# First cross attention, second phase: scores in eights, and sums of exponentials kept over a whole head group

**Profiler page.** The page is one execution under the profiler, slowest core; times in us unless marked ns, Lnnn a source line. Parts: engine busy times, 40 slices in busy tenths (PEclk is TensorE's granted clock), DMA queues, the critical chain, the costliest instruction groups (busy, mean ns, idle before and its releaser), DMA issues. The chain is left out here.

```text
span 1914.3 us, 24960 instructions
## 1 busy us (share of the span) xinstructions
PE 1660.5 (87%) x8696; PEld 922.1 (48%) x8696; DVE 1297.6 (68%) x3319; ACT 1114.1 (58%) x2102; POOL 324.8 (17%) x298
## 2 busy tenths in 40 slices
PE   5899999999997999999999997774348896789797
PEld 4466666666653444444444443543116544532686
DVE  3578777777785788788788786796865525562542
ACT  3566666666666998999989994524612142125331
POOL 3424242323201000000000002531532103110000
PEclk9899999999997999999999998887578598759899
DMA  6433333333326455454454534202024302700320
GB/s 172 151 119 129 124 124 129 133 132 133 132 89 150 113 121 119 112 128 115 114 128 112 124 81 126 109 1 89 0 72 94 88 2 72 157 4 2 98 101 22
DMA packets 103601, 192.35 MB, mean 100 GB/s; under 512 B 9012, under 2 KB 13140, under 8 KB 102964
## 3 DMA queue, kind: packets, MB, share of 16 engines
q1 hardware_dynamic: 103476, 190.75, 35.2%
HBM read 123.38 MB, written 51.42 MB: 91 GB/s over the span
## 5 line engine op out<-in xcount | busy, mean ns | idle before, releaser
L526 ACT ACTIVATE mix_probs<-l0x_bank 128x512 f32<-128x512 f32 x1024 | 515.2, 632 | 55.3 <-PE l0x_bank L590 54.2
L370 DVE CUSTOM_DVE_ANT_0 cm_above<-l0x_bank,cm_above 128x256 f32<-128x256 f32 x1024 | 373.0, 421 | 126.8 <-ACT cm_above L317 126.5
L557 DVE TENSOR_TENSOR mix_halves<-mix_probs 128x1024 f32<-128x1024 f32 x256 | 308.0, 1224 | 120.4 <-ACT mix_probs L526 106.7
L317 ACT ACTIVATE cm_above<-l0x_bank 128x512 f32<-128x512 f32 x512 | 280.0, 600 | 126.8 <-PE l0x_bank L402 126.2
L590 PE MATMUL l0x_bank<-l0x_qs,mix_ks 98*128 98x512 f32 x1024 | 287.9, 417 | 8.8 <-DMA l0x_qs<-mix_nm 8.6
L590 PEld LDWEIGHTS l0x_bank<-l0x_qs,mix_ks 98*128 98x128 f32 x1024 | 181.0, 190 | 184.8 <-ACT mix_probs L526 126.2
L609 PE MATMUL l0x_bank<-mix_probs,mix_v 128*32 128x512 f32 x2048 | 254.6, 600 | 0.9 <-issue 0.9
L41 PE MATMUL l0x_bank<-cm_wv,cm_ctx 128*128 128x512 f32 x768 | 214.1, 414 | 0.0
L41 PE MATMUL l0x_bank<-cm_ctx,cm_wk 128*128 128x512 f32 x768 | 210.4, 411 | 1.4 <-DVE prep_q_lo L271 1.4
L563 DVE TENSOR_TENSOR mix_psums<-mix_halves 128x512 f32<-128x512 f32 x256 | 170.0, 685 | 0.0
L41 PEld LDWEIGHTS l0x_bank<-cm_wv,cm_ctx 128*128 128x128 f32 x768 | 135.4, 189 | 54.5 <-issue 31.4
(11 more groups left out here) (337 smaller groups left out, 1937.8 us busy)
## 6 DMA issues: line engine op xcount, KB each, us to landing
mix_ks<-ctx_keys SPq DMA_DIRECT2D x192, 256.0 KB, 4.5
ctx_keys<-cm_k_cut SPq DMA_DIRECT2D x32, 1024.0 KB, 4.3
cm_ctx_raw<-ctxT SPq DMA_DIRECT2D x32, 512.0 KB, 6.7
ctx_values<-cm_v SPq DMA_DIRECT2D x16, 1024.0 KB, 5.3
mix_v<-ctx_values SPq DMA_DIRECT2D x64, 256.0 KB, 2.7
w_raw<-L_ffn_w SPq DMA_DIRECT2D x2, 4096.0 KB, 14.4
xc_ks<-xc_cut SPq DMA_DIRECT2D x12, 256.0 KB, 5.2
xc_qs<-xc_cut SPq DMA_DIRECT2D x12, 256.0 KB, 5.1
```

What stands on the lines that cost most here:

```text
L317: nc.scalar.activation(above[n % MX_SLOTS][:], bank[:, b:b + 2, HALF:], ACT.Relu).then_inc(max_cut, 1)
L370: nc.vector.tensor_tensor_reduce(out=rest, in0=bank[:, b + j, 0:HALF], in1=rest, scale=1.0, scalar=-FAR, op0=ALU.add, op1=ALU.max, accum_o ...
L526: nc.scalar.activation(probs[n % NPROBS][:, j, t, :], bank[:, i % RING, :], ACT.Exp, scale=SCALE).then_inc(ring_read, 1)
L557: nc.vector.tensor_tensor(halves[i % 2][:], p[:, j, 0:2, :], p[:, j, 2:4, :], ALU.add).then_inc(halved, 1)
```

**Old kernel.**

| what | value |
|---|---|
| median of 3 runs | 1919.48 us (1916.22 to 1919.61) |
| profiled execution, its own time | 1916.13 us |
| its span in the trace | 1914.3 us |
| PE, DVE, ACT busy in the span | 87%, 68%, 58% |
| exponentials (L526) | 1024, 515.2 us busy |
| additions L557 and L563 | 256 and 256, 308.0 and 170.0 us busy |
| scores L590, mixing L609, add-ups L596 on PE | 287.9, 254.6 and 69.1 us busy |

**Reference program.**

```python
q, k, v = proj(query, W_q), proj(key, W_k), proj(value, W_v)   # key = value = context
scores = jnp.einsum('bhqd,bhkd->bhqk', q, k) * scale
p_attn = jax.nn.softmax(scores, axis=-1)
x = jnp.einsum('bhqk,bhkd->bhqd', p_attn, v)
return x.transpose(0, 2, 1, 3).reshape(B, S, D_MODEL) @ W_o.T
```

**Modification.** Scores, mixing and exponentials go in batches of two tiles: eight scores, then the mixing of the two tiles before. VectorE adds each tile of four heads, 2048 elements a partition, to a running total in `psums`; a total covers 16 units, which is one head group (`SPAN`). The first addition of a group takes two tiles at once, so that a group has 63. `add_up` runs once for each group. ScalarE may overwrite a `probs` tile pair as soon as that pair has been mixed and added, no longer only once its whole unit has.

```diff
-MIX_BATCHES = HPG * (KT * UNITS + 1) // RING + 2
+SPAN = 16
+BATCH = 2
@@ ScalarE
-                        if n >= NPROBS and t == 0 and j == 0:
-                            act.wait_ge(pv_full, KT * (n - NPROBS + 1))
-                            act.wait_ge(halved, HPG * (n - NPROBS + 1))
+                        if n >= NPROBS and t % BATCH == 0 and j == 0:
+                            act.wait_ge(pv_full, KT * (n - NPROBS) + t + BATCH)
+                            act.wait_ge(tile_added, KT * (n - NPROBS) + t + BATCH)
@@ VectorE
-                p = probs[n % NPROBS]
-                for j in range(HPG + 1):
-                    if j < HPG:
-                        dve.wait_ge(ring_read, TILES * n + HPG * (KT - 1) + j + 1)
-                        i = HPG * n + j
-                        if i >= 2:
-                            dve.wait_ge(dve_summed, i - 1)
-                        nc.vector.tensor_tensor(halves[i % 2][:], p[:, j, 0:2, :], p[:, j, 2:4, :], ALU.add).then_inc(halved, 1)
-                    if j > 0:
-                        i = HPG * n + j - 1
-                        if j == 1 and n >= 2:
-                            dve.wait_ge(sum_full, n - 1)
-                        dve.wait_ge(halved, i + 1)
-                        nc.vector.tensor_tensor(psums[n % 2][:, j - 1, :], halves[i % 2][:, 0, :], halves[i % 2][:, 1, :], ALU.add).then_inc(dve_summed, 1)
+                p, total, first = probs[n % NPROBS], psums[n // SPAN % 2], n % SPAN == 0
+                for t in range(1 if first else 0, KT):
+                    m = KT * n + t
+                    dve.wait_ge(ring_read, HPG * (m + 1))
+                    if first and t == 1:
+                        if n >= 2 * SPAN:
+                            dve.wait_ge(sum_full, n // SPAN - 1)
+                        nc.vector.tensor_tensor(total[:], p[:, :, 0, :], p[:, :, 1, :], ALU.add).then_inc(tile_added, 2)
+                    else:
+                        dve.wait_ge(tile_added, m)
+                        nc.vector.tensor_tensor(total[:], total[:], p[:, :, t, :], ALU.add).then_inc(tile_added, 1)
@@ TensorE
-            def add_up(n):
-                pe.wait_ge(dve_summed, HPG * (n + 1))
+            def add_up(a):
+                pe.wait_ge(tile_added, KT * SPAN * (a + 1))
                 for j in range(HPG):
-                    ins = nc.tensor.matmul(bank[DH * j:DH * j + DH, sums, :], ones_at[:, n // CHUNKS, :], psums[n % 2][:, j, :],
-                                           start=(n == 0), stop=(n == UNITS - 1))
+                    ins = nc.tensor.matmul(bank[DH * j:DH * j + DH, sums, :], ones_at[:, SPAN * a // CHUNKS, :], psums[a % 2][:, j, :],
+                                           start=(a == 0), stop=(a == UNITS // SPAN - 1))
@@
-            for b in range(MIX_BATCHES):
-                while scored < min(RING * (b + 1), TILES * UNITS):
-                    score(scored)
-                    scored += 1
-                if added < UNITS and RING * b > TILES * added + 24:
-                    add_up(added)
-                    added += 1
-                while mixed < min(RING * b // HPG - 1, KT * UNITS):
-                    mix(mixed)
-                    mixed += 1
+            for m in range(0, KT * UNITS + BATCH, BATCH):
+                if m < KT * UNITS:
+                    for i in range(HPG * m, HPG * (m + BATCH)):
+                        score(i)
+                if m >= KT * (SPAN + 1) and m % (KT * SPAN) == KT:
+                    add_up(m // (KT * SPAN) - 1)
+                if m >= BATCH:
+                    for t in range(m - BATCH, m):
+                        mix(t)
+            add_up(UNITS // SPAN - 1)
```

More of the change, by code:

```diff
@@ L467, in context_mixing @@
         psums = [s.sb(f"psums{i}", [P, HPG, TOK], F32) for i in range(2)]
-        halves = [s.sb(f"halves{i}", [P, 2, TOK], F32) for i in range(2)]
         mx = s.sb("mx", [P, KT, P], F32)
@@ L477, in context_mixing @@
         ring_full, ring_read, pv_full, pv_read = s.sem("ring_full"), s.sem("ring_read"), s.sem("pv_full"), s.sem("pv_read")
-        halved, dve_summed, sum_full, summed = s.sem("halved"), s.sem("dve_summed"), s.sem("sum_full"), s.sem("summed")
+        tile_added, sum_full, summed = s.sem("tile_added"), s.sem("sum_full"), s.sem("summed")
         SET_UP = 2 + 2 * (G - 1)
@@ L567, in _ @@
                     nc.vector.tensor_copy(O[:, g, :], bank[:, pv, :]).then_inc(pv_read, 1)
-            dve.wait_ge(sum_full, UNITS)
+            dve.wait_ge(sum_full, UNITS // SPAN)
             nc.vector.tensor_copy(L[:], bank[:, sums, :]).then_inc(summed, 1)
@@ L611, in mix @@
                 ins.then_inc(pv_full, 1)
-            scored = mixed = added = 0
-            for b in range(MIX_BATCHES):
-                while scored < min(RING * (b + 1), TILES * UNITS):
-                    score(scored)
-                    scored += 1
-                if added < UNITS and RING * b > TILES * added + 24:
-                    add_up(added)
-                    added += 1
-                while mixed < min(RING * b // HPG - 1, KT * UNITS):
-                    mix(mixed)
-                    mixed += 1
-            assert mixed == KT * UNITS and scored == TILES * UNITS
-            for n in range(added, UNITS):
-                add_up(n)
+            for m in range(0, KT * UNITS + BATCH, BATCH):
[8 more added lines that the diff above has]
+            add_up(UNITS // SPAN - 1)
         keep["done"] = [(summed, 1), (pv_read, G)]
```

**Effect.** Slower: a run takes 1.7% more time than it did.

The changed kernel takes 1950.31 us (median of 4 runs, 1948.11 to 1955.16) against 1919.36 us: 31 us more. The ratio on record for the runs is 1.0169 (95% interval 1.0147 to 1.0191); the quotient of the two medians is 1.0161. The profiled execution took 1950.98 us, its span is 1949.2 us.

A forecast was written before the change was run, and what follows sets the result against it. VectorE was to become the bound: 252 chained additions of 2.41 us, 607 us, run from 596 to 1203 us; with copies and last sums, the copy of L starts 36 us later, giving 1955 us, range 1938 to 1966.

The forecast's parts named there:

- one addition of 2048 elements, from the lengths of 1024 and 512: VectorE's new additions: 1024 more elements cost 1.07 us, so one of 2048 lasts 1.23 + 1.07 = 2.30 us.
- gap behind a direct predecessor: On VectorE: an addition waiting for the one directly before starts 0.11 us after its end, making 2.41 us each.
- first addition starts at: VectorE's additions start at 596 us: first exponential at 591.9 us, and eight of them take 4 us.
- copy of L (the finished sums) starts at: VectorE's copy at the phase's end starts at about 1207 us instead of 1170.76.
- delay of the copy of L: VectorE's copy of the finished sums starts 36 us later than in the kernel before.
- what follows that copy: The rest of the kernel behind the copy of L was claimed to be unchanged.
- the strongest way to a faster kernel: VectorE's chained additions keep the independent pace, about 2.21 us: 557 us in all, kernel about 1905 us; faster had 0.07.

**Why the prediction was right.**

The prediction said that the kernel would go from 1919.48 to 1955 us, since VectorE's additions would become the bound of the phase. It took 1950.31 us, within the range of 1938 to 1966.

**The main cause.** The phase went from 8.918 to 9.471 us for a unit because VectorE's 252 additions of 2048 elements follow each other every 2.40 us, about 604 us in all, while everything else in the changed kernel needs 7.93 us for a unit, about 508 us. Three runs show it. With the new additions alone, in TensorE's old order, a unit took 9.467 us and the kernel 1955.43 us. With one addition of four left out, the changed kernel took 1856.09 us and 7.93 us for a unit, with ScalarE busy for 143.21 of 144 us. With TensorE's new order alone the kernel took 1910.06 us, so that order lost nothing.

**Where the 604 us come from.** Two things made VectorE's part grow. A running total takes in all four tiles of a unit, 4 x 2048 elements a partition, where the old tree turned four tiles into one with 4 x 1024 + 4 x 512, three quarters of that. And nearly every addition waits for the one directly before it, because it reads what that one wrote. With the same 252 additions spread over two totals the instructions still lasted 2.28 us, but started every 2.20 us instead of every 2.40, and the kernel took 1917.58 us. So the elements account for about 554 us (252 x 2.20) and the chain for about 50 (252 x 0.20). In the chain an addition both waits for its predecessor and reads that one's result. The kernel before points to the wait: behind an addition of 512 elements, the next started after 0.79 us where it waited for it, only to overwrite what it had read, and after 0.60 us where it didn't wait for it. No run separates the two for the running total. The chain thus explains most of the loss against before, and the elements most of why there was nothing to win: at 2.20 us VectorE still needs 8.7 us for a unit, more than the 7.93 of the rest.

**The terms of the sum.**

| step of the prediction | predicted | measured |
|---|---|---|
| one addition of 2048 elements, from the lengths of 1024 and 512 | 2.30 us | 2.292 us |
| gap behind a direct predecessor | 0.11 us | 0.105 us |
| first addition starts at | 596 us | 597.20 us |
| copy of L (the finished sums) starts at | 1207 us | 1205.43 us |
| delay of the copy of L | 36 us | 34.7 us |
| what follows that copy | unchanged | 743.8 us against 743.5 |

The gap came from a single pair of old additions of 512 and 1024 elements, one of which had to wait for the one directly before it; that it holds at 2048 was an assumption, and the trace bears it out. Without it the sum would have come out 28 us lower (252 x 0.11). The Trainium skill (VectorE: DVE Perf Modes, section on the TRN2 errata) gives (N + 151) / 0.96 ns for a float32 addition of two tensors, and 2291 ns for 2048 elements; the trace agrees, with 2292 ns. The Trainium skill (VectorE: DVE Perf Modes, section on the DRAIN you can't avoid) reports equal times for a chain of copies with a semaphore after each and with one only after the last. Here a wait on the direct predecessor made the pace 2.40 us and one on the addition before that 2.20 us; for this kernel the measurement decides.

**What it didn't see.** It left TensorE and ScalarE out at the ends of the groups. VectorE lags behind there, so that O, the group's mixed values, is copied late, and TensorE may not mix the next group before that copy. The timeline of the changed kernel:

```profile
748.68 0.68 DVE L564 COPY top_O<-l0x_bank 128x512 f32<-128x512 f32 x1
749.28 2.28 DVE L557 TENSOR_TENSOR mix_psums<-mix_probs 128x2048 f32<-128x2048 f32 x1
751.66 9.48 DVE L560 TENSOR_TENSOR mix_psums<-mix_psums,mix_probs 128x2048 f32<-128x2048 f32 x4
...
753.86 4.03 ACT L526 ACTIVATE mix_probs<-l0x_bank 128x512 f32<-128x512 f32 x8 [10.55 <-PE l0x_bank L587]
...
761.48 7.08 DVE L560 TENSOR_TENSOR mix_psums<-mix_psums,mix_probs 128x2048 f32<-128x2048 f32 x3 [0.33 <-ACT mix_probs L526]
```

ScalarE stood still for 10.55 us, but VectorE had tiles in hand and waited only 0.33 us, so this cost the changed kernel next to nothing. It counts as soon as VectorE is faster: with two totals VectorE waited about 8 us in this way.

**The other side.** The prediction named as the strongest way to a faster kernel that chained additions might keep the pace of independent ones, with about 1905 us. In the changed kernel they don't. Where two totals let them have it, the time was 1917.58 us and not 1905, mainly because of the waits for exponentials at the group ends.

**What to carry to other kernels.**

Before work moves from one engine to another, price the receiving engine's whole phase, in elements and in waits on itself, and set that beside what the other engines need without it; here 604 us stood against 508. A running total over tiles costs one addition for each tile and makes each wait for the last; a tree over four tiles has a quarter less to add, and two totals in turn take the wait on the direct predecessor away (0.20 us of 2.40 here). When an engine lags, look at what waits for it at the ends of groups: that stall comes into the path once the lagging engine is made faster.

**What the runs showed of the hardware.**

While TensorE stood still at a group's end in the changed kernel, its granted clock fell to 0.50 (1.2 GHz) and came back only after it had worked again. Windows, with the columns of the earlier trace rows (us; busy us of PE, PEld, DVE, ACT, POOL; clock, DMA share, GB/s):

```profile
720.00:740.00 20.00, 18.20 (x99) 7.41 (x97) 19.07 (x10) 16.81 (x34) 0.00 (x0) 1.00 0.48 115
740.00:744.00 4.00, 0.93 (x2) 0.31 (x2) 3.86 (x2) 3.32 (x7) 0.00 (x0) 0.71 0.56 136
744.00:748.00 4.00, 0.00 (x0) 0.00 (x0) 3.82 (x2) 0.00 (x0) 0.00 (x0) 0.50 0.34 73
748.00:752.00 4.00, 2.54 (x13) 0.68 (x16) 3.90 (x4) 0.00 (x0) 0.00 (x0) 0.50 0.00 0
752.00:756.00 4.00, 4.00 (x16) 2.22 (x8) 3.90 (x2) 2.14 (x5) 0.00 (x0) 0.58 0.00 0
756.00:760.00 4.00, 4.00 (x30) 1.65 (x30) 3.79 (x3) 2.51 (x6) 0.00 (x0) 1.00 0.01 3
```

The first eight scores after the stall took 3.17 us against 2.18 in the steady state. With one addition of four left out TensorE had no such stall, and the clock was 1.00 from 736 to 1024 us, with two group ends inside. None of this is on the changed kernel's path, since VectorE had tiles in hand.
